# Row-group attention: shift rows on ScalarE's queue, a bank of its own for the k projection, same-slot results, and masks written ahead of the scores

**Trace summary.** How to read it: one execution, slowest core, us unless ns; L and a number is a source line. 1 busy time by engine, 2 the same in 40 slices (tenths; PEclk the granted TensorE clock), 3 DMA queues, 4 the chain that set the end, 5 groups by cost and what they waited for, 6 DMA issues and landing times. The chain is left out here.

```text
span 1960.6 us, 31167 instructions
## 1 busy us (share of the span) xinstructions
PE 1419.1 (72%) x10601; PEld 894.1 (46%) x10601; DVE 1120.8 (57%) x2792; ACT 896.8 (46%) x1340; POOL 915.6 (47%) x885
## 2 busy tenths in 40 slices
PE   2578877777777677787877788784665559999940
PEld 1344434444444344443444444342444447777730
DVE  2455556656665556556665566552544366666656
ACT  1144434444444344444444344451544338878844
POOL 0024434454445344443445344554566654555566
PEclk9576778877887888778778777876988779999975
DMA  4423433333334433343334333202545454666626
GB/s 65 64 39 51 59 49 42 54 54 59 42 56 54 55 43 50 53 55 50 42 55 57 54 43 53 31 10 84 157 144 162 140 186 176 231 226 225 224 97 195
DMA packets 122838, 175.83 MB, mean 90 GB/s; under 512 B 16197, under 2 KB 76535, under 8 KB 116650
## 3 DMA queue, kind: packets, MB, share of 16 engines
q1 hardware_dynamic: 113594, 156.90, 37.7%
q0 software_dynamic: 9088, 16.94, 2.5%
HBM read 86.17 MB, written 37.92 MB: 63 GB/s over the span
## 5 line engine op out<-in xcount | busy, mean ns | idle before, releaser
L457 DVE TENSOR_REDUCE maxima<-pair 128x2 f32<-128x512 f32 (+1 forms) x768 | 493.4, 684 | 492.9 <-PE pair L648 492.2
L365 ACT ACTIVATE probs<-pair 128x1024 f32<-128x1024 f32 x384 | 393.5, 1025 | 723.4 <-PE pair L637 723.2
L282 POOL TENSOR_SCALAR_AFFINE_SELECT probs<-probs 128x512 f32<-128x512 f32 (+1 forms) x384 | 301.2, 790 | 751.6 <-ACT probs L365 751.0
L629 PE MATMUL pair<-k_stack,q_stack 24*128 24x256 f32 (+1 forms) x2048 | 256.8, 352 | 224.1 <-DMA q_stack<-shift_rows 158.1
L629 PEld LDWEIGHTS pair<-k_stack,q_stack 24*128 24x128 f32 x2048 | 179.5, 222 | 337.7 <-issue 217.2
L682 PE MATMUL pair<-probs,v_aug 128*32 128x512 f32 (+1 forms) x2048 | 270.9, 662 | 20.6 <-DVE part_lo L441 18.8
L637 PE MATMUL pair<-q_stack,k_stack 25*128 25x128 f32 (+1 forms) x2048 | 257.3, 356 | 5.5 <-ACT probs L365 5.4
L1386 DVE TENSOR_TENSOR h_lo<-h,h_hi 128x512 fp32r<-128x512 f32 x220 | 159.2, 724 | 177.3 <-ACT h_hi L1195 177.2
L1117 POOL DMA_INDIRECT y_dram<-y_row,xin x156 | 154.0, 987 | 136.8 <-DVE y_row L1344 97.0
L648 PE MATMUL pair<-causal,ident_bf 128*128 128x256 bf16 (+1 forms) x768 | 207.5, 359 | 0.0
L295 POOL TENSOR_TENSOR y_rstd<-y_veps,neg_half 128x32 f32<-128x32 f32 x32 | 173.7, 5429 | 25.9 <-DVE y_veps L489 25.9
(11 more groups left out here) (191 smaller groups left out, 2372.6 us busy)
## 6 DMA issues: line engine op xcount, KB each, us to landing
w_block<-w_dram SPq DMA_DIRECT2D x39, 1024.0 KB, 5.0
q_stack<-part_hi SPq DMA_DIRECT2D x256, 64.0 KB
k_stack<-part_hi SPq DMA_DIRECT2D x256, 64.0 KB
xin<-xs_dram SPq DMA_DIRECT2D x39, 260.0 KB, 4.6
q_stack<-part_lo SPq DMA_DIRECT2D x128, 64.0 KB
k_stack<-part_lo SPq DMA_DIRECT2D x128, 64.0 KB
rec<-x_dram SPq DMA_DIRECT2D x16, 512.0 KB, 6.7
w_dram<-fw_stage SPq DMA_DIRECT2D x8, 1024.0 KB, 5.3
```

What stands on the lines that cost most here:

```text
L282: nc.gpsimd.affine_select(out=v, in_=v, compare_op=ALU.is_ge, fill=0.0, base=0, pattern=[[0, v.shape[1]], [1, P]], channel_multiplier=-1). ...
L365: nc.scalar.activation(probs[s // 6][:, s % 6].rearrange("p b q -> p (b q)"), exp_pair[:].rearrange("p b q -> p (b q)"), ACT.Exp, scale=SC ...
L457: nc.vector.reduce_max(dst, src, AX.X).then_inc(max_done, 1)
L629: mm(max_bank[(c + b) % 3][:, a * w:(a + 1) * w], q[r, g, at:at + P], k[r, g, m * T:m * T + w], start=(a == 0), stop=False, skip_group_che ...
```

**Old kernel.**

- median of three runs: 1968.27 us
- the profiled execution: 1962.39 us, span 1960.6 us
- TensorE (PE) busy: 1419.1 us, 72%
- VectorE (DVE) busy: 1120.8 us, 57%
- ScalarE (ACT) busy: 896.8 us, 46%
- GpSimd (POOL) busy: 915.6 us, 47%
- mean granted TensorE clock of the core: 0.801
- granted clock from 90 to 1300 us (attention): 0.78

**Task.**

```python
q1, q2, k1, k2 = heads(q1_w, hs), heads(q2_w, hs), heads(k1_w, hs), heads(k2_w, hs)   # x @ w
v = heads(v_w, 2 * hs)
att1 = softmax(where(causal, einsum('bhqd,bhkd->bhqk', q1, k1) * scale, -inf))
att2 = softmax(where(causal, einsum('bhqd,bhkd->bhqk', q2, k2) * scale, -inf))
att = att1 - lam * att2
y = einsum('bhqk,bhkd->bhqd', att, v)
y = (y - mean(y)) / sqrt(var(y) + EPS) * (1.0 - LAMBDA_INIT)
x = layernorm(x + y.transpose(0, 2, 1, 3).reshape(B, T, 2 * C) @ c_w)
x = layernorm(x + ffn(x))     # the routed feed-forward, untouched by the change
```

**Patch.** Five things change in the attention. The shift rows are sent from ScalarE's DMA queue instead of SyncE's, and SyncE issues the spreads of a batch in one go at slot 5. The k projection (j = 1) is written to n_bank instead of y_bank, so that it waits for the saved values and not for the subtraction of the q projection; later users of n_bank wait for part_done in turn. Many results are taken one slot earlier than before, in the slot in which they are made or the next (save_y, high_part, low_part, transpose_y, combine). The transposition of x and that of the heads change places. The matmul that adds the causal mask is issued ahead of the score matmuls, opening the accumulation of the bank, and the last score matmul of a bank closes it and signals the maxima. The diff, without lines that only give new slot numbers to the same calls on GpSimd:

```diff
@@ -220,12 +220,6 @@
                     sp.dma_start(stack[at:at + HS].bitcast(F32), part_lo[j][32 * u:32 * u + 32].bitcast(F32)
                                  ).then_inc(stack_in[j][n % 4], 16)
 
-            def send_shift(n, o):
-
-                sp.wait_ge(shift_saved, 2 * n + o + 1)
-                sp.dma_start(q_stack[n % 4][ROWS:P:32, 2 * o:2 * o + 2, :].bitcast(F32), shift_rows[o][:].bitcast(F32)
-                             ).then_inc(shift_in[o], 16)
-
             for n in range(2):
                 for j in range(2):
                     spread_high(n, j)
@@ -234,27 +228,20 @@
                 sp.dma_start(x_in[n][:], x_t[n + 2]).then_inc(x_in_loaded[n], 16)
             for i in range(B + 4):
                 for s in range(SLOTS):
-                    if s == 9 and live(i + 4):
-                        sp.wait_ge(xT_ready, i + 3)
-                        sp.dma_start(x_in[i % 2][:], x_t[i + 4]).then_inc(x_in_loaded[i % 2], 16)
                     if s == 1 and live(i - 3):
                         wait(sp, z_done, i - 3)
                         sp.dma_start(x_res[:], x_t[i - 3]).then_inc(x_res_loaded, 16)
-                    if s == 2 and live(i - 1):
-                        send_shift(i - 1, 1)
-                    if s == 6 and live(i + 2):
-                        spread_high(i + 2, 0)
-                        spread_low(i + 2, 0)
-                    if s == 8 and live(i + 2):
-                        spread_high(i + 2, 1)
-                    if s == 8 and live(i):
-                        send_shift(i, 0)
-                    if s == 8 and live(i + 2):
-                        spread_low(i + 2, 1)
                     if s == 4 and live(i - 4):
                         n = i - 4
                         sp.wait_ge(x1_done, n + 1)
                         sp.dma_start(t["x1"][:, NQT * n:NQT * n + NQT, :], x1[:]).then_inc(x1_stored, 16)
+                    if s == 4 and live(i + 4):
+                        sp.wait_ge(xT_ready, i + 3)
+                        sp.dma_start(x_in[i % 2][:], x_t[i + 4]).then_inc(x_in_loaded[i % 2], 16)
+                    if s == 5 and live(i + 2):
+                        for j in range(2):
+                            spread_high(i + 2, j)
+                            spread_low(i + 2, j)
             sp.wait_ge(x1_stored, 16 * B)
 
         @block.gpsimd
...
@@ -335,7 +322,7 @@
                 act.wait_ge(part_ready, 2 * n + j + 1)
                 if n > 0:
                     act.wait_ge(stack_in[j][(n - 1) % 4], STACK_IN * ((n - 1) // 4 + 1))
-                nc.scalar.activation(part_hi[j][:], y_bank, ACT.Copy).then_inc(part_hi_done, 1)
+                nc.scalar.activation(part_hi[j][:], (y_bank, n_bank)[j], ACT.Copy).then_inc(part_hi_done, 1)
 
             def save_v(n):
                 act.wait_ge(v_ready, n + 1)
@@ -349,6 +336,12 @@
                 wait(act, shift_in[o], 16 * n)
                 nc.scalar.activation(shift_rows[o][:], n_bank[0:4 * UNITS, 0:T], ACT.Copy).then_inc(shift_saved, 1)
 
+            def send_shift(n, o):
+
+                act.wait_ge(shift_saved, 2 * n + o + 1)
+                act.dma_start(q_stack[n % 4][ROWS:P:32, 2 * o:2 * o + 2, :].bitcast(F32), shift_rows[o][:].bitcast(F32)
+                              ).then_inc(shift_in[o], 16)
+
             def save_y(n, g):
                 act.wait_ge(y_ready, QUADS * n + g + 1)
                 wait(act, yt_ready, QUADS * n + g - 1)
@@ -369,34 +362,38 @@
             for n in range(2):
                 high_x(n)
                 high_part(n, 0)
+                save_v(n)
                 high_part(n, 1)
-                save_v(n)
             high_x(2)
             for i in range(B + 4):
                 for s in range(SLOTS):
                     if live(i - 1):
                         exponential(i - 1, s)
-                    if s == 1 and live(i - 2):
+                    if s == 0 and live(i - 2):
                         save_y(i - 2, 2)
+                    if s == 1 and live(i - 1):
+                        save_shift(i - 1, 1)
+                    if s == 2 and live(i - 2):
+                        save_y(i - 2, 3)
                     if s == 2 and live(i - 1):
-                        save_shift(i - 1, 1)
-                    if s == 3 and live(i - 2):
-                        save_y(i - 2, 3)
+                        send_shift(i - 1, 1)
+                    if s == 3 and live(i + 2):
+                        save_v(i + 2)
                     if s == 4 and live(i + 2):
-                        save_v(i + 2)
+                        high_part(i + 2, 0)
                     if s == 5 and live(i + 2):
-                        high_part(i + 2, 0)
-                    if s == 7 and live(i + 2):
                         high_part(i + 2, 1)
+                    if s == 6 and live(i + 3):
+                        high_x(i + 3)
+                    if s == 7 and live(i):
+                        save_shift(i, 0)
                     if s == 7 and live(i - 3):
                         save_heads(i - 3)
                     if s == 8 and live(i):
-                        save_shift(i, 0)
-                    if s == 9 and live(i - 1):
+                        send_shift(i, 0)
+                    if s == 8 and live(i - 1):
                         save_y(i - 1, 0)
-                    if s == 9 and live(i + 3):
-                        high_x(i + 3)
-                    if s == 11 and live(i - 1):
+                    if s == 10 and live(i - 1):
                         save_y(i - 1, 1)
 
         @block.vector
@@ -438,7 +435,7 @@
 
             def low_part(n, j):
                 dve.wait_ge(part_hi_done, 2 * n + j + 1)
-                nc.vector.tensor_sub(part_lo[j][:], y_bank, part_hi[j][:]).then_inc(part_done, 1)
+                nc.vector.tensor_sub(part_lo[j][:], (y_bank, n_bank)[j], part_hi[j][:]).then_inc(part_done, 1)
 
             def maximum(n, s, b):
 
@@ -528,11 +525,11 @@
             low_x(2)
             for i in range(B + 4):
                 for s in range(SLOTS):
+                    if s == 5 and live(i + 2):
+                        low_part(i + 2, 0)
                     if s == 6 and live(i + 2):
-                        low_part(i + 2, 0)
-                    if s == 8 and live(i + 2):
                         low_part(i + 2, 1)
-                    if s == 10 and live(i + 3):
+                    if s == 7 and live(i + 3):
                         low_x(i + 3)
                     if live(i):
                         maximum(i, s, 0)
@@ -541,21 +538,21 @@
                         aggregate(i - 4)
                         add_eps(i - 4)
                     if s == 1 and live(i - 2):
-                        combine(i - 2, 1)
+                        combine(i - 2, 2)
                     if s == 3 and live(i - 2):
-                        combine(i - 2, 2)
+                        combine(i - 2, 3)
                     if s == 4 and live(i - 4):
                         normalize(i - 4)
-                    if s == 5 and live(i - 2):
-                        combine(i - 2, 3)
-                    if s == 7 and live(i - 2):
+                    if s == 6 and live(i - 2):
                         variance(i - 2)
+                    if s == 9 and live(i - 1):
+                        combine(i - 1, 0)
+                    if s == 9 and live(i - 3):
+                        residual(i - 3)
                     if s == 10 and live(i - 3):
-                        residual(i - 3)
-                    if s == 11 and live(i - 3):
                         count(i - 3)
                     if s == 11 and live(i - 1):
-                        combine(i - 1, 0)
+                        combine(i - 1, 1)
 
         @block.tensor
         def _(pe):
@@ -569,7 +566,7 @@
 
             def turn_x(n):
                 pe.wait_ge(x_in_loaded[n % 2], 16 * (n // 2 + 1))
-                wait(pe, nT_saved, n - 5)
+                wait(pe, combined, QUADS * (n - 4))
                 if n in (1, 2):
                     pe.wait_ge(xT_saved, n)
                 for k in range(NQT):
@@ -582,16 +579,17 @@
                     pe.wait_ge(xT_saved, n + 1)
                     wait(pe, y_saved, QUADS * (n - 3))
                 else:
-                    pe.wait_ge(part_done, 2 * n + 1)
+                    pe.wait_ge(v_saved, n + 1)
+                dst = (y_bank, n_bank)[j]
                 for m in range(2):
-                    last = product3(y_bank[:, m * T:(m + 1) * T], w_hi[:, 2 * j + m, :], w_lo[:, 2 * j + m, :],
+                    last = product3(dst[:, m * T:(m + 1) * T], w_hi[:, 2 * j + m, :], w_lo[:, 2 * j + m, :],
                                     xT_hi[:], xT_lo[:], m == 0)
                 last.then_inc(part_ready, 1)
 
             def values(n):
                 pe.wait_ge(xT_saved, n + 1)
-                if n == 1:
-                    pe.wait_ge(v_saved, 1)
+                if n in (1, 2):
+                    pe.wait_ge(part_done, 2 * n)
```

(57 more changed lines are left out.)

**Forecast.** TensorE was taken to set the attention stage's pace, with visible waits. From 1968 us: minus 142 (shift wait), 55 (bank), 45 (clock), plus 12 (sends), about 1738 us; 8 times in 10 between 1660 and 1850.

**Outcome.** Faster: a run takes 15.3% less time than it did.

The changed kernel takes 1664.38 us (median of 4 runs, 1664.14 to 1664.96) against 1966.55 us before: ratio 0.8468, 95% interval 0.8451 to 0.8484. One run of the kernel before took 5379.15 us, and one of the first experiment's kernel 1766.77 us; ratios leave such slow runs out. The forecast was 1738 us, between 1660 and 1850.

A forecast was written before the change was run, and what follows sets the result against it.

The forecast's parts named there:

- The wait for the shift vanishes, 142 us: TensorE's 158.1 us wait at line 629, made by queue order, not transfer size: nine tenths gone, 142 us.
- The clock gives back 45 us: TensorE's granted clock: fewer idle gaps give 45 us back, not more, as VectorE's 24 us come close behind.
- The own bank gives 55 us: n_bank for the k projection removes its part_lo wait; values and attend 0 wait less: 55 of 73 us.
- ScalarE's sends cost 12 us: ScalarE issues 64 shift sends of 0.56 us, 36 us; a third lies between scores and exponentials: 12 us lost.
- Masks in front cost nothing and hand the maxima over earlier: Masks laid in front at the scores: no added matmul, maxima handed over some tenths earlier; no term in the sum.
- Taking results in the same slot: Same-slot subtractions make VectorE wait for ScalarE; in the slower case, same-slot waits and sends stretch the exponentials 1 us per batch.
- The way in which the kernel was to end slower: Shift still lands late, sharing DMA engines with spreads; sends and same-slot waits stretch exponentials: about 2000 us; over 2% slower, 0.05.

The follow-up runs named there:

- the first experiment: Kernel before with one call moved: SyncE issues the first-half shift rows ahead of the spreads of k, same queue; 1748.75 us, ratio 0.8873.

**Why the sum came out near, and which of its terms did not.**

The main cause is that the shift rows of the first half batch were issued too late. In the batch read from the trace before, SyncE issued them 7.1 us after they were saved, behind eight spreads that take 6.64 us to issue, and TensorE waited for their landing 29 times, 158.1 us in all. With nothing changed but that call moved ahead of the spreads, on the same queue, the kernel took 1749 us instead of 1967: 218 of the 302 us. With the rest of the change and the shift behind the spreads again it took 1899 us, with 173.8 us of those waits. Both directions agree, and the forecast named this cause. It saw the remedy in a queue without spreads, though; the reordering does as much on SyncE's own queue.

How its steps stand:

- The wait for the shift vanishes, 142 us: right in kind. The wait fell from 158.1 to 1.3 us. Of the gain by the order alone, 133 us are idle time of TensorE and 80 us its busy time.
- The clock gives back 45 us: this gain was counted too small. TensorE's busy time fell by 80 us when only the shift was moved, as the mean granted clock rose from 0.801 to 0.843; in the four kernels that keep the order of the matmuls, busy time times clock stays between 1129 and 1137 us. In the whole change busy time fell by 102 us for the same 10601 matmuls, at 0.880; with the masks put back behind the scores it fell by 140 us, at 0.883. So the 102 us are what the masks in front leave of about 140. The forecast held this term down because VectorE comes close behind; VectorE does stand at 24.9 us of a batch of 30.2, but that bound was not met.
- The own bank gives 55 us: too large. With the k projection put back into the shared bank the changed kernel took 1686 us, 22 us more. The waits for part_lo (41.9 us) came back, but idle time fell by 16 us in sum, since TensorE had other waits at the same place; the price was 41 us of busy time, at a mean clock of 0.822 instead of 0.880 in the profiled executions. The forecast also let the values wait for less, but their waits are the same in both kernels but for the first batches.
- ScalarE's sends cost 12 us: not seen. The shift sent from ScalarE at once gave 1745 us, from SyncE ahead of the spreads 1749 us, and the intervals of the two ratios overlap. The Trainium skill, DMA: Bandwidth & Descriptors, section "Issuing engines are not separate DMA queues", says that transfers started by different engines run on the same DMA engines and interleave, and that spreading them over engines saves only the time of issuing. The runs agree: the new queue gave 1745 against 1749 us once the order was right, and sent one slot later on that queue, where no packet of the transfer moved for 5.9 us while spreads did, the kernel took 1827 us.
- Masks in front cost nothing and hand the maxima over earlier: wrong. With the masks put back behind the scores the kernel took 1637 us, 27 us less than with the change as it is. VectorE waits 158.4 us for the scores with the masks in front and 158.8 us with them behind, so no earlier handing over shows. In one slot the same matmuls took 0.11 us less with the masks behind. The trace shows the scores of the four row groups starting 0.53 us after the start of a pair of 512-column masks, and a matmul on the whole array 0.25 us after it. That the array must empty before it changes between the two forms is my reading and was not run by itself. The Trainium skill, TensorEngine Tiling (Array Packing), section "Tiling Modes", states that a change of the tiling mode drains TensorE; the 0.53 us fit that, but the number of such changes per slot is much the same in both orders, so it does not prove why one order is dearer. Why the masks in front cost 27 us stays open.
- Taking results in the same slot was counted only as a cost. The whole change without the early shift is worth 68 us; with the bank's 22 us taken off and the masks' 27 us added back, some 73 us are left, if the terms add, for the same-slot results together with the exchanged transpositions, the spreads sent in one go and the earlier load of x. None of these was run alone. TensorE's wait for exponentials at the scores was 63.3 us when only the order was changed, and 14.9 us in the changed kernel with its masks put behind; its wait for the maxima rose from 20.7 to 62.0 us.

The way in which the kernel was to end slower, with the shift landing late because it shares the DMA engines with the spreads, did not decide. Half of it is true: the shift, which lands within 1.89 us when it is issued in a slot without spreads, took a median of 9.7 us before and 8.3 us on ScalarE's queue one slot later. But in the changed kernel it lands a median of 6.1 us after its issue, and the scores that need it come 10.2 us after the issue in the batch read, so some 4 us are left over.

So the sum came out near partly by luck. Gains counted too small or not at all (the shift with its clock, 218 us against 187; 73 us for the same-slot results and what came with them) and a cost that did not come (12 us for the sends) outweigh a gain counted too large (the bank, 22 us against 55) and a cost that was not counted (27 us for the masks). Together that is 56 of the 74 us that lie between 1738 and 1664.

**What to carry to other kernels.**

For every small transfer that an engine waits for, read how long after its data were ready it was issued. If large transfers that nobody needs soon are issued ahead of it, swap them before giving it another queue. Count what idle time of TensorE costs in clock as well: here 133 us of the one came with 80 us of the other. And when several edits come together, undo each one: here one of them cost 27 us inside a gain of 302.

**What the runs showed of the hardware.**

- A transfer of 16 KB landed 1.81 to 1.89 us after its issue in a slot without spreads (kernel before). Issued among spreads of 64 KB it took a median of 9.7 us on SyncE's queue behind them, 6.8 us on that queue ahead of eight of them, 8.3 us on ScalarE's queue one slot later and 7.0 us there at once. The 0.55 us of issuing are little beside that. I had expected a queue with nothing else on it to be faster.
- The granted clock of the whole execution rose as waits of TensorE were removed: 0.795 to 0.821 before, 0.843 to 0.868 with the order alone changed, 0.852 to 0.880 with the whole change. Waits of 41.9 us put back at the projection went with 0.822 to 0.824, though the idle time in sum did not grow.
- Behind the start of two masks of 512 bf16 columns the scores of the row groups started after 0.53 us, and a matmul on the whole array after 0.25 us.
